# Graph-transformer layer on one core: an edge tile's chain put into one step ahead of node work, and a landing wait before each tile's first gather

**Profiler page.** One profiled execution on the slowest core, in us unless ns is written; L12 is line 12 of the kernel. 1 busy time (PEld: TensorE's weight loads), 2 busy tenths in 40 slices (PEclk: granted clock), 3 DMA queues, 4 the chain that ended last, 5 costly groups with the idle time before them and its releaser, 6 DMA issues. The chain is left out here.

```text
span 1414.5 us, 28096 instructions
## 1 busy us (share of the span) xinstructions
PE 1046.8 (74%) x6567; PEld 831.7 (59%) x6567; DVE 1070.9 (76%) x2779; ACT 558.1 (39%) x1347; POOL 845.9 (60%) x872
## 2 busy tenths in 40 slices
PE   1499847755578878797788888878778887888750
PEld 1377635533366666676576666666566666766740
DVE  7888737666587788778778877877877787786457
ACT  2244334320144443444344344444434434444520
POOL 5000046776777777777777777777777777770000
PEclk9999968985689999989999999999999999999975
DMA  9455576654555555655555555555555555551005
GB/s 275 151 193 190 175 134 185 177 153 126 154 152 151 155 158 141 160 151 152 149 155 158 139 158 154 147 150 154 157 141 158 155 150 149 153 153 49 14 0 182
DMA packets 165939, 210.71 MB, mean 149 GB/s; under 512 B 51115, under 2 KB 130539, under 8 KB 165791
## 3 DMA queue, kind: packets, MB, share of 16 engines
q0 software_dynamic: 39936, 110.81, 30.0%
q1 hardware_dynamic: 125959, 99.41, 24.2%
HBM read 165.80 MB, written 44.30 MB: 149 GB/s over the span
## 5 line engine op out<-in xcount | busy, mean ns | idle before, releaser
L652 POOL DMA_INDIRECT ring<-feat_d,idx x832 | 820.5, 986 | 271.0 <-issue 259.1
L1152 DVE TENSOR_TENSOR ring<-ring,bank 128x1024 f32<-128x1024 f32 x208 | 239.8, 1216 | 6.5 <-issue 6.4
L1522 PE MATMUL bank<-ring,hot 128*64 128x265 f32 x1664 | 216.6, 403 | 32.2 <-DVE ring L1152 32.1
L1551 PEld LDWEIGHTS bank<-late,w_s 128*128 128x128 f32 x1568 | 232.2, 234 | 12.3 <-ACT late L1380 6.5
L1551 PE MATMUL bank<-late,w_s 128*128 128x128 f32 x1568 | 228.9, 316 | 5.5 <-ACT late L1380 5.5
L1501 PE MATMUL bank<-w_s,hT 128*128 128x256 f32 x784 | 182.4, 386 | 3.6 <-ACT hT L1387 3.6
L1522 PEld LDWEIGHTS bank<-ring,hot 128*64 128x64 f32 x1664 | 116.7, 140 | 94.1 <-issue 35.2
L1501 PEld LDWEIGHTS bank<-w_s,hT 128*128 128x128 f32 x784 | 147.0, 193 | 23.6 <-ACT hT L1387 4.0
L1387 ACT ACTIVATE hT<-bank,b_s 128x128 f32<-128x128 f32 x392 | 111.0, 371 | 91.4 <-PE bank L1551 91.3
L1106 DVE COPY idx<-srcT 128x16 int32 (+1 forms) x50 | 15.7, 314 | 157.7 <-DMA ring<-feat_d,idx 157.7
L1489 PE MATMUL bank<-ident,srow 16*128 16x16 f32 x208 | 32.5, 267 | 137.1 <-DVE srow L1126 137.1
(11 more groups left out here) (231 smaller groups left out, 1763.1 us busy)
## 6 DMA issues: line engine op xcount, KB each, us to landing
parts_d<-wout SPq DMA_DIRECT2D x208, 66.2 KB
lists<-dloc_d SPq DMA_DIRECT2D x104, 128.0 KB
ring<-feat_d,idx POOLq DMA_INDIRECT x832, 3.0
parts_d<-hot SPq DMA_DIRECT2D x50, 265.0 KB, 2.6
parts<-parts_d SPq DMA_DIRECT2D x49, 265.0 KB
xs<-in_x SPq DMA_DIRECT2D x74, 128.0 KB, 3.0
feat_d<-parts SPq DMA_DIRECT2D x49, 130.0 KB, 2.5
big<-in_x SPq DMA_DIRECT2D x7, 896.0 KB, 11.2
```

The source lines that it names most:

```text
L652: pool.indirect_dma_start(out=ring[:, u * TI + q, 0:AW], out_offset=None, in_=feat_d, in_offset=bass.IndirectOffsetOnAxis(ap=idx[:, u, q:q ...
L1152: V.tensor_tensor(feats, feats, ex[:, g * TG:(g + 1) * TG, :].unsqueeze(3) .to_broadcast([P, TG, HEADS, HD]), ALU.mult).then_inc(S("scaled ...
L1522: mm = T.matmul(bank[2 + n][c * WIN:(c + 1) * WIN, 0:SW], hot[:, q, :], ring[:, u * TI + q, 0:SW], start=(j == 0), stop=(j == TG - 1))
L1551: mm = T.matmul(bank[6 + m // 4][:, (m % 4) * P:(m % 4 + 1) * P], w1_s[:, t, m * P:(m + 1) * P], xn2T[:, t * P:(t + 1) * P], start=(t == 0 ...
```

**Timings so far.**

| what | before |
|---|---|
| median of 3 runs | 1415.48 us (1414.44 to 1416.71) |
| the profiled execution's own time | 1416.29 us |
| its span | 1414.5 us |
| VectorE (DVE) busy | 1070.9 us, 76% |
| TensorE (PE) busy | 1046.8 us, 74% |
| GpSimd (POOL) busy | 845.9 us, 60% |
| ScalarE (ACT) busy | 558.1 us, 39% |
| busiest group: 832 gathers on GpSimd | 820.5 us busy, 271.0 us idle just before them |

**Computes.**

```python
xn = layernorm(x)
# GNN branch: attention over the edges of each target node
h = (xn @ W).reshape(-1, 4, 64)
a_src, a_dst = einsum(h, att_src), einsum(h, att_dst)
e = leaky_relu(a_src[src] + a_dst[dst], 0.2)
m = segment_max(e, dst); ex = exp(e - m[dst]); s = segment_sum(ex, dst)
gnn = sigmoid(segment_sum((ex / s[dst])[:, :, None] * h[src], dst) + bias)
# mixer branch: linear attention (context = softmax(k).T @ v) times a gate, then a projection
mix = (q @ context) * sigmoid(gelu(xn @ Wg1 + bg1) @ Wg2 + bg2) @ Wproj + bproj
x = x + gnn + mix
# feed-forward on the 3124 (= 6250 / 2 - 1) nodes of highest weight w = layernorm(x) @ wr + br
xn2 = layernorm(x)
out = x + where(selected, (gelu(xn2 @ w1 + b1) @ w2 + b2) * w, 0) + xn2
```

**Patch.** Each engine's list of functions is reordered. In one step an edge tile now goes from the landing of its rows to its stored sums: scaling and window sums move from step k+1 (`WINDOWS`) into step k (`EDGES`), ahead of node-tile work on VectorE and TensorE. The scores matmul of tile k+1 is done in step k (`scores_ahead`). The lags of the node tiles shrink (merge 6 to 5, sum 7 to 6, feed-forward 8 to 7, output 9 to 8; the second feed-forward product joins the first's step), the first feed-forward product is cut in two halves that lie between other TensorE work, and the last node tile's feed-forward products lie within the threshold search. The exponents (`ex`) move to another PSUM bank. Node loads are split in two (`load_node` without x, and `load_x`). On GpSimd the first gather of tile k also waits until the last four gathers of tile k-1 have landed (`rows_in{1 - u}{GI - 1}`). The gathers themselves, their number and their size are as before.

```diff
@@ -40,7 +40,7 @@
 RW = 266
 SW = C + 2 * HEADS + 1
 
-LAG_MERGE, LAG_SUM, LAG_FF1, LAG_FF2 = 6, 7, 8, 9
+LAG_MERGE, LAG_SUM, LAG_FF1, LAG_OUT = 5, 6, 7, 8
 
 
...
@@ -824,8 +824,8 @@
 
         bk_e, bk_t, bk_m, bk_o = bank[0], bank[1], bank[4], bank[5]
         bk_c = (bank[4], bank[7])
-        ex = bk_o[:, C:C + TI * HEADS].rearrange("p (q h) -> p q h", h=HEADS)
-        iota_ps = bk_o[:, C + TI * HEADS:C + TI * HEADS + WIN]
+        ex = bk_e[:, C:C + TI * HEADS].rearrange("p (q h) -> p q h", h=HEADS)
+        iota_ps = bk_e[:, C + TI * HEADS:C + TI * HEADS + WIN]
         MCOL = TI * SPLIT
         slot = [slice(u * TI, (u + 1) * TI) for u in range(2)]
...
@@ -851,24 +851,25 @@
             with eng.Fori(loop_from // 2, loop_to // 2) as half:
                 for u in range(2):
                     body(half * 2 + u, u)
-            for k in range(loop_to, NT + LAG_FF2):
+            for k in range(loop_to, NT + LAG_FF1):
                 body(k, k % 2)
 
 
         CHUNKS = [(0, 12)] + [(n, n + 4) for n in range(12, 44, 4)] + [(44, NT)]
         CONTEXT_A = lambda f: (0, 5, lambda k, u: f(2 * k + 1, u))
         CONTEXT_B = lambda f: (0, 4, lambda k, u: f(2 * k + 2, u))
-        FOLD = lambda f: (5, 6, f)
+        FOLD = lambda f: (4, 5, f)
         ROUNDS = 8
 
-        SEARCH = [lambda f, k=NT + LAG_FF1 - 1 + n: (k, k + 1, f) for n in range(2)]
-        DIGITS = [0, 2, ROUNDS]
+        SEARCH = lambda f: (NT + LAG_SUM - 1, NT + LAG_SUM, f)
         EDGES = lambda f: (0, NI, f)
-        WINDOWS = lambda f: (1, NI + 1, f)
+        AHEAD = lambda f: (0, NI - 1, f)
+        NODE_AHEAD = lambda f: (LAG_MERGE - 1, NT + LAG_MERGE - 1, f)
         MERGE = lambda f: (LAG_MERGE, NT + LAG_MERGE, f)
         SUM = lambda f: (LAG_SUM, NT + LAG_SUM, f)
-        FF1 = lambda f: (LAG_FF1, NT + LAG_FF1, f)
-        FF2 = lambda f: (LAG_FF2, NT - 1 + LAG_FF2, f)
+        FF1 = lambda f: (LAG_FF1, NT - 1 + LAG_FF1, f)
+        GELU = lambda f: (LAG_FF1, NT + LAG_FF1, f)
+        OUT = lambda f: (LAG_OUT, NT - 2 + LAG_OUT, f)
 
 
@@ -889,12 +890,16 @@
             def _(pool):
                 def fill(k, u):
                     for g in range(GI):
-                        made, used = number(pool, k + 1), None
+                        made, used, landed = number(pool, k + 1), None, None
                         if not known_below(k, 2):
                             used = number(pool, NB * (k - 2) + g // 2 + 1)
+                        if g == 0 and not known_below(k, 1):
+                            landed = (f"rows_in{1 - u}{GI - 1}", number(pool, 32 * (k - 1 - (1 - u)) + 64))
                         pool.wait_ge(S("idx_made"), 2)
                         if g == 0:
                             pool.wait_ge(S("idx_made"), made)
+                        if landed is not None:
+                            pool.wait_ge(S(landed[0]), landed[1])
                         if used is not None:
                             pool.wait_ge(S("sums_done"), used)
@@ -906,8 +911,10 @@
 
             @block.sync
             def _(sp):
-                def base(k, g):
-                    return sp.value_load(base_i[0:1, bass.ds(k * GI + g, 1)], min_val=0, max_val=n_nodes - 1)
+                def addresses(of, k, top):
+                    return nc.values_load_multi_w_load_instructions(
+                        of[0:1, bass.ds(k * GI, GI)], engines=[mybir.EngineType.SP], min_val=0, max_val=top,
+                        skip_runtime_bounds_check_because="node indices and the clamped rows made from them")[1]
 
                 def prefetch_lists(k, u):
...
@@ -938,44 +945,49 @@
                                  ).then_inc(S("brk_in"), 16)
 
                 def ahead(k, u):
+                    prefetch_rows(k + 1, 1 - u)
                     prefetch_lists(k + 1, 1 - u)
-                    prefetch_rows(k + 1, 1 - u)
 
                 def breaks_ahead(k, u):
                     prefetch_breaks(k + 1, 1 - u)
 
                 def windows(k, u):
 
+                    first = addresses(write_i, k, NT * P)
                     for g in range(GI):
-                        first = sp.value_load(write_i[0:1, bass.ds(k * GI + g, 1)], min_val=0, max_val=NT * P)
                         c, n = g % 2, g // 2
                         kept, landed = number(sp, NB * k + n + 1), number(sp, 16 * (NB * k + n))
                         sp.wait_ge(S("sums_kept"), kept)
                         if not (known_below(k, 1) and g < 2):
                             sp.wait_ge(S(f"window_out{c}"), landed)
-                        sp.dma_start(part_d[c][bass.ds(first, WIN), :], wout[c * WIN:(c + 1) * WIN, n, :]
+                        sp.dma_start(part_d[c][bass.ds(first[g], WIN), :], wout[c * WIN:(c + 1) * WIN, n, :]
                                      ).then_inc(S(f"window_out{g % 2}"), 16)
 
                 def load_node(i, u):
 
-                    upto = i + LAG_MERGE - 1
+                    upto = i + LAG_MERGE
                     upto = number(sp, 32 * (min(upto, NI) if isinstance(i, int) else upto))
                     free = None if known_below(i, 2) else number(sp, i - 1)
                     sp.wait_ge(S("idx_made"), 2)
                     if known_below(i, 2):
                         sp.wait_ge(S("wqc_kept"), 1)
                     if free is not None:
-                        sp.wait_ge(S("x1_made"), free)
                         sp.wait_ge(S("merged"), free)
                         sp.wait_ge(S("gate_done"), free)
                     for n in range(2):
                         sp.wait_ge(S(f"window_out{n}"), upto)
-                    rows = bass.ds(i * P, P)
+                    sp.dma_start(parts[:, u, :, :], parts_d[:, bass.ds(i * P, P), :].rearrange("n p c -> p n c")
+                                 ).then_inc(S(f"node_in{u}"), 16)
                     sp.dma_start(hidT[:, u, :], hid_d[bass.ds(i, 1), :, :].rearrange("a b c -> (a b) c")
                                  ).then_inc(S(f"node_in{u}"), 16)
-                    sp.dma_start(parts[:, u, :, :], parts_d[:, rows, :].rearrange("n p c -> p n c")
-                                 ).then_inc(S(f"node_in{u}"), 16)
-                    sp.dma_start(xs[:, u, :], x[rows, :]).then_inc(S(f"node_in{u}"), 16)
+
+                def load_x(i, u):
+
+                    if known_below(i, 2):
+                        sp.wait_ge(S("wqc_kept"), 1)
+                    else:
+                        sp.wait_ge(S("x1_made"), i - 1)
+                    sp.dma_start(xs[:, u, :], x[bass.ds(i * P, P), :]).then_inc(S(f"x_in{u}"), 16)
 
                 def load_again(i, u):
                     if not known_below(i, 4):
...
 
-                steps(sp, [CONTEXT_A(context), MERGE(load_node), (0, NI - 1, ahead), WINDOWS(windows), CONTEXT_B(context),
-                           (0, NI - 1, breaks_ahead)])
+                steps(sp, [CONTEXT_A(context), AHEAD(ahead), MERGE(load_x), CONTEXT_B(context), AHEAD(breaks_ahead),
+                           EDGES(windows), NODE_AHEAD(load_node)])
 
...
@@ -1092,13 +1104,17 @@
                                     m[:, 10:14].unsqueeze(1).to_broadcast([P, 2, HEADS]), ALU.subtract
                                     ).then_inc(S("merge_asked"), 1)
 
-                def scores(k, u):
+                def target_scores(k, u):
 
                     to = lk[:, u, :, :].rearrange("p j x -> p (j x)")
                     dve.wait_ge(S("scores_done"), k + 1)
                     V.tensor_reduce(to.rearrange("p (q h) -> p q h", h=HEADS),
                                     bk_e[:, 0:MCOL].rearrange("p (q n h) -> p q h n", n=3, h=HEADS), AX_X, ALU.add
                                     ).then_inc(S("dst_summed"), 1)
+
+                def scores(k, u):
+
+                    to = lk[:, u, :, :].rearrange("p j x -> p (j x)")
                     for g in range(GI):
                         dve.wait_ge(S(f"rows_in{u}{g}"), 32 * (k - u) + 64)
 
@@ -1131,14 +1147,14 @@
                     dve.wait_ge(S("max_turned"), k + 1)
                     if not known_below(k, 1):
                         dve.wait_ge(S("ex_made"), 2 * k)
-                    V.tensor_tensor(diff[:, :, :].rearrange("p j x -> p (j x)"),
-                                    lk[:, u, :, :].rearrange("p j x -> p (j x)"), bk_e[:, MCOL:MCOL + TG * TI],
-                                    ALU.subtract).then_inc(S("diff_made"), 1)
                     last = lastT[:, bass.ds(k, 1), :].rearrange("p a q -> p (a q)")
                     V.tensor_tensor(ring[:, slot[u], C + HEADS:C + 2 * HEADS].rearrange("p (g j) h -> p j g h", g=GI),
                                     bk_e[:, MCOL:MCOL + TG * TI].rearrange("p (j g h) -> p j g h", j=TG, g=GI),
                                     last.rearrange("p (g j) -> p j g", g=GI).unsqueeze(3)
                                     .to_broadcast([P, TG, GI, HEADS]), ALU.mult).then_inc(S("maxcol_made"), 1)
```

(96 more changed lines are left out.)

**After the run.** The edit cost 9.5% of the run time.

The changed kernel took 1548.99 us in the median of 8 runs (1547.77 to 1551.46); the kernel before took 1414.66 us in the median of 8 runs, the three of the table above among them. The ratio is 1.0952, with a 95% interval of 1.0938 to 1.0967: 134 us slower, above the stated range.

The account below looks back on a forecast made before the run. The prediction took GpSimd's issue of gathers to bound the gather stage. From 1415 us, plus 102 us for the landing waits, less 17 us at the end, it forecast 1500 us, range 1474 to 1532 us.

Parts of the forecast that it names:

- GpSimd's issue of gathers sets the pace: Gather stage: GpSimd starts gathers 1.30 us apart, 20.8 us per edge tile; reordering the other engines cannot shorten it.
- an edge tile's chain and the node work: Within each edge tile's step: this work, some 20 us by estimate, should fit below the new step of about 22.8 us.
- the first gather of a tile starts behind the landing: Tile boundaries on GpSimd: the new wait adds 2.0 us at each of 51 tiles, 102 us more.
- the end, with one lag less and no separate step for the scaling: From last landing to search: 58 us in place of 75 us, 17 us less.
- The way to the other side: Gather stage keeps its length, the wait hidden or gathers faster; only the end shortens, 1398 us; chance of faster 0.07.

**Why the prediction had the direction and missed the size.**

The cause is the landing wait: GpSimd's first gather of an edge tile waits until the last four gathers of the tile before have landed. GpSimd sets the pace of the gather stage, and the wait stops it at each of 51 tile boundaries: its idle time before the first gathers of tiles grew from 24.6 to 159.7 us. Without the wait the changed kernel took 1404.9 us, 1% less than the 1420.1 us of the kernel before on the same chip; with the wait alone put into the kernel before it took 1543.9 us in one run, 124 us more. The whole change took 1549.0 us against 1414.7 us.

- **That GpSimd's issue of gathers sets the pace, so that the new order cannot shorten the stage.** Right. With the new order alone the tile period (from one tile's first gather to the next tile's) is 20.65 us, against 20.74 us before, and 16 gathers at 1.25 us make 20.0 us of it.
- **That an edge tile's chain and the node work, some 20 us, fit below the new period.** Right, with little to spare. No rows were added up to these 20 us. In the changed kernel VectorE waits 3.5 us on the mean for rows in a period of 23.9 us, so all else takes 20.4 us; without the wait it is 0.6 us in 20.65 us.
- **That the first gather of a tile starts behind the landing, at 2.0 us a tile, 102 us in all.** This is the first step that failed. The mechanism is right, and the term is too small: it was reckoned as 3.05 us to the landing and 0.2 us to wake and issue, less 1.26 us. Measured, from the last gather's start to VectorE's copy, which the same rows release, it is 3.21 us, and from there to the next gather's start another 0.82 us (0.80 to 0.93 in 44 tiles, and the same in the kernel with the wait alone). The 0.2 us was a guess that no row carried; the gap behind back-to-back gathers (0.30 us) is not the gap behind a wait that blocks. That restart alone, 0.62 us more at each of 51 boundaries, is 32 us. GpSimd's idle time before gathers grew by 135 us, not 102. A wait that is already met showed no cost: with it moved to the rows of the third group of four gathers, which land earlier, the kernel took 1406.1 us, against 1404.9 us without it.
- **What the prediction had no term for: the collision that the wait sets up.** This is the second step that failed; that the gathers themselves would keep their length was taken for granted. The wait fixes where in VectorE's chain the gathers start, and in the new order the third gather of a tile starts 0.04 to 0.51 us into the second of the two scans that make the running maxima, in all 45 tiles from the eighth on. In 43 of them it lasts 1.46 to 1.93 us instead of 0.95 us; in the other two, which start 0.04 us into the scan, it keeps its 0.95 us. Gathers met that scan before too, but 0.3 to 1.1 us into it, and the gathers' busy time grew by 24 us net. With the scan's second operand read from PSUM the third gather fell back to 0.95 us and the time to 1525.3 us, 1.0742 times before, where the whole change is at 1.0952. With the wait but the old order the third gather lasts 0.99 us.
- **That the end, with one lag less and no separate step for the scaling, gives back 17 us.** Nearly right: 22 us, and 21 us with the new order alone (120.3 us behind the last gather's start against 141.4 us). From the last landing to the search it is 55.6 us, where 58 us were forecast and 75 us were measured before.
- **The way to the other side, that the wait hides in time which GpSimd loses anyway, or that gathers into a drained queue go faster.** It did not happen. The gathers whose start does not meet the second scan last 0.95 us in the median, as before, and the last rows of a tile land no sooner: VectorE's copy comes 3.21 us behind the last gather's start, against 3.09 us before.

In the sum, 102 became 135 for the waits, 24 came from longer gathers, nearly all of it the collision, and 17 became 22: 137 us in the profiled spans, where 85 was forecast.

**What to carry to other kernels.**

Where an engine issues transfers back to back and sets the pace, as GpSimd does here, expect a wait for the landing of its own last transfer to cost, at every use, the landing plus the restart less the usual distance between two transfers. Here that was 3.21 and 0.82 less some 1.3 us, and the new order won back only the 22 us at the end. The same wait on transfers some places earlier showed no cost. Price such a wait from a boundary where the engine truly blocks, not from the gap between back-to-back instructions. A wait can also fix the phase of two engines, as it did here, so look which instructions of the other engine the first few behind it will meet.

**What the hardware showed that was not expected.**

A gather that starts within a VectorE scan whose two operands lie in SBUF ends a fixed time, about 0.76 us, behind the scan's end, if it starts 0.05 to about 1 us into the scan. In the changed kernel a gather that starts 0.05 us into the 1.21 us scan is 0.97 us longer than usual, at 0.14 us 0.88 us, at 0.43 us 0.59 us, at 0.54 us 0.49 us: 1.02 us less the offset. Two that started at 0.04 us were not lengthened. In the kernel without the wait, where the offsets spread, it is the same line up to about 1 us, behind which nothing is added. The first scan, with one operand in PSUM, lengthened none of 47 gathers that started at the same offsets. The kernel before pays for this collision too: 50 of its gathers start within the second scan, and together they take 19 us more than at 0.95 us each; with the operand moved in the changed kernel GpSimd's busy time in gathers, 800.9 us, is below the 820.5 us of before. What moving it brings without the landing wait was not run.

The Trainium skill, "SBUF — State Buffer", section "Who interferes with whom", states that a VectorE instruction with two SBUF inputs contends with a GpSimd instruction that reads SBUF, that such contention is an exclusive lock, and that with at most one SBUF input there is no contention outside VectorE's two-port modes. The traces agree: from 0.05 to 0.54 us into the scan a gather is 0.97 to 0.49 us longer with both operands in SBUF, and 0.00 us with one moved to PSUM. That it is the gather's read of its indices from SBUF that is held up is inferred; no run here shows it.
